# One-layer attention and fp4 feed-forward kernel: the work behind the attention placed in the next block's turns, and diagonal masks of the scores as matrix products

**Profiler page.** How to read it: one execution, slowest core, us unless ns; L and a number is a source line. 1 busy time by engine, 2 the same in 40 slices (tenths; PEclk the granted TensorE clock), 3 DMA queues, 4 the chain that set the end, 5 groups by cost and what they waited for, 6 DMA issues and landing times. The chain is left out here.

```text
span 999.7 us, 50105 instructions
## 1 busy us (share of the span) xinstructions
PE 847.4 (85%) x21425; PEld 636.6 (64%) x21425; DVE 810.9 (81%) x1225; ACT 740.2 (74%) x1374; POOL 289.5 (29%) x1002
## 2 busy tenths in 40 slices
PE   4759999999999999999999999999999973453252
PEld 2416777777777777777777777777777753242242
DVE  4358989889898889898888988898988935689784
ACT  4517989889898989898888989898989852332321
POOL 3362233322232322223233323223322241112211
PEclk9758999999999999999999999999999987675775
DMA  9731112221122211122211122222122000000000
GB/s 241 214 94 50 53 51 58 58 60 54 52 54 56 63 56 55 52 56 58 61 54 53 52 56 61 57 57 53 52 55 63 13 6 0 1 0 0 12 10 21
DMA packets 38970, 54.23 MB, mean 54 GB/s; under 512 B 8921, under 2 KB 30361, under 8 KB 38553
## 3 DMA queue, kind: packets, MB, share of 16 engines
q1 hardware_dynamic: 35840, 48.86, 17.6%
q10 hardware_dynamic: 2912, 2.19, 0.9%
HBM read 44.98 MB, written 5.77 MB: 51 GB/s over the span
## 5 line engine op out<-in xcount | busy, mean ns | idle before, releaser
L647 ACT ACTIVATE et<-banks 128x512 f32<-128x512 f32 x1088 | 645.5, 599 | 79.2 <-PE banks L575 30.4
L575 PE MATMUL banks<-qst,kst 98*32 98x512 bf16 (+3 forms) x4864 | 423.0, 347 | 0.3 <-DMA qst<-shT 0.3
L700 DVE CUSTOM_DVE_ANT_0 masked_scores<-banks,strip 128x1024 bf16<-128x1024 f32 x272 | 333.1, 1225 | 58.0 <-PE banks L528 37.2
L601 PE MATMUL banks<-et,vst 128*32 128x128 f32 x8704 | 349.5, 272 | 7.8 <-ACT o_raw L659 5.5
L705 DVE TENSOR_REDUCE mx<-banks 128x1 f32<-128x1024 f32 x240 | 293.9, 1225 | 34.6 <-PE banks L522 15.3
L601 PEld LDWEIGHTS banks<-et,vst 128*32 128x32 f32 x8704 | 260.6, 109 | 66.9 <-ACT et L647 15.2
L522 PE MATMUL banks<-kst,qst 96*32 96x512 bf16 (+13 forms) x2560 | 189.6, 341 | 13.2 <-DMA qst<-parts_q 7.2
L528 PE MATMUL banks<-kst,qst 96*32 96x512 bf16 (+11 forms) x2496 | 193.5, 348 | 2.4 <-DVE mx L711 2.0
L575 PEld LDWEIGHTS banks<-qst,kst 98*32 98x32 bf16 x4864 | 161.1, 96 | 34.2 <-ACT et L647 2.6
L522 PEld LDWEIGHTS banks<-kst,qst 96*32 96x32 bf16 x2560 | 78.1, 97 | 53.5 <-issue 30.7
L528 PEld LDWEIGHTS banks<-kst,qst 96*32 96x32 bf16 x2496 | 79.0, 98 | 35.8 <-DVE mx L705 3.3
(11 more groups left out here) (141 smaller groups left out, 745.5 us busy)
## 6 DMA issues: line engine op xcount, KB each, us to landing
kst<-parts_k SPq DMA_DIRECT2D x128, 96.0 KB
kst<-parts_k SPq DMA_DIRECT2D x128, 64.0 KB
qst<-parts_q SPq DMA_DIRECT2D x128, 48.0 KB
kst<-parts_k SPq DMA_DIRECT2D x128, 32.0 KB
qst<-parts_q SPq DMA_DIRECT2D x128, 32.0 KB
parts_q<-prt SPq DMA_DIRECT2D x21, 128.0 KB, 4.7
turn_sb<-turn SPq DMA_DIRECT2D x8, 256.0 KB, 8.0
qst<-parts_q SPq DMA_DIRECT2D x128, 16.0 KB
```

The source lines that it names most:

```text
L575: ins = pe.matmul(o[32 * g:32 * g + 32, cols], kst[0:STACK_ROWS, r, v, j], qst[0:STACK_ROWS, r, v, cols], start=(cols.start == 0), stop=(c ...
L601: ins = pe.matmul(pv_bank[32 * x:32 * x + 32, out_cols], vst[:, u % 3, jb, :], et[:, g, 128 * x:128 * x + 128], start=(p == 0), stop=(p == T),
L647: act.activation(et[:, n % ETS, :], piece(m), ACT.Exp, scale=SCALE).then_inc(piece_taken, 1)
L700: dve.tensor_tensor_reduce(out=masked_scores[:, e % SLOTS, :], in0=slot(e), in1=strip[:, at:at + 1024], scale=1.0, scalar=-3.0e38, op0=ALU ...
```

**Timings so far.**

- time, median of 3 runs: 1003.06 us (1002.17 to 1003.11)
- the profiled execution's own time: 1001.47 us
- its span in the profile: 999.7 us
- busy in the span: TensorE / VectorE / ScalarE / GpSimd: 847.4 / 810.9 / 740.2 / 289.5 us
- last copy of the attention's sums (`o_raw`) starts: 815.59 us
- first transpose of the sums in `finish`: 821.67 us

**Reference program.**

```python
Q, K, V = x @ Wq, x @ Wk, x @ Wv                      # split into 16 heads of 8
scores = (Q K^T + u K^T + rel_shift(Q r^T + v r^T)) / sqrt(8)
x = layernorm(x + softmax(scores) V @ Wo + bo)
def fp4(x):                                           # blocks of 16 in the last dimension
    scale = max(max(abs(xb)) / 6, 1e-12)
    return GRID[searchsorted(MID, abs(xb / scale))] * sign(xb) * scale
h = silu(fp4(x) @ fp4(w_gate)^T) * (fp4(x) @ fp4(w_up)^T)
x = layernorm(x + fp4(h) @ fp4(w_down)^T)
```

**Modification.**

`finish` and the class `Fp4` are gone. What they did for a block of 512 queries is a list of stages, and each stage has a place, counted in turns (nine to a unit) from the end of the block's own 16 units. The stages of blocks 0 to 2 run inside the next block's units, the last block's behind the attention (`LAST`). Stages that need a bank take the next of the three that the score pieces use (`ring`), and ScalarE copies each out. The elementwise work of blocks 0 to 2 and of the weights is GpSimd's, that of the last block VectorE's; an fp4 chain is cut into five steps with a place each. Silu is made of Tanh, and the variance by `bn_stats`. The mask of the pieces on the diagonal is added to the scores by TensorE before the exponential; only the seventeenth piece of a unit is still masked by GpSimd. The values trail the scores by six pieces instead of four.

```diff
+    PLACES = {("values", 0): -88, ("values", 1): -52, ("values", 2): -16, ("shifts", 0): 0, ("ez", 0): 1,
+              ("next", 0): 2, ("next", 2): 3, ("values", 3): 21, ("den", 0): 22, ("rden", 0): 24, ("mean", 0): 25,
+              ("mean", 2): 26, ("mean_T", 0): 30, ("wo", 0): 32, ("sum1", 0): 33, ("sum1", 2): 34,
+              ("stats1", 0): 37, ("stats1", 1): 38, ("stats1", 2): 39, ("stats1", 3): 40, ("rstd1", 0): 41,
+              ("norm1", 0): 42, ("norm1", 2): 43, ("x_parts", 0): 47, ("x_scale", 0): 49}
+    PLACES.update({("xq", y, k): 50 + 2 * k for y in (0,) for k in range(5)})
+    PLACES.update({("xq", 2, k): 60 + 2 * k for k in range(5)})
+    PLACES[("xq_T", 0)] = 73
+    PLACES.update({("gate", y): 75 + 2 * y for y in range(TILES)})
+    PLACES.update({("up", y): 76 + 2 * y for y in range(TILES)})
+    PLACES.update({("hid", y): 78 + 2 * y for y in range(TILES)})
+    PLACES.update({("h_parts", 0): 84, ("h_scale", 0): 86, ("h_parts", 2): 90, ("h_scale", 2): 92})
+    PLACES.update({("hq", y, k): 87 + 9 * y + 2 * k - (k == 4) for y in range(TILES) for k in range(5)})
+    PLACES.update({("hq_T", y): 99 + 9 * y for y in range(TILES)})
+    PLACES.update({("down", y): 101 + 9 * y for y in range(TILES)})
+    PLACES.update({("sum2", y): 102 + 9 * y for y in range(TILES)})
+    PLACES.update({("stats2", y): 106 + 9 * y for y in range(TILES)})
+    PLACES.update({("rstd2", 0): 134, ("norm2", 0): 135, ("norm2", 2): 136})
...
+    BANK_STAGES = ("values", "mean_T", "wo", "xq_T", "gate", "up", "hq_T", "down", "w_T")
...
+        def quantize(eng, dst, m, s, width, side, first, ready, count, total, steps):
...
+            if 0 in steps:
...
+                link(eng, eng.tensor_tensor(blocks(a_), blocks(m), wide(inv[:, side, blk], BLK), ALU.mult))
+                eng.tensor_scalar(low, a_, 1.0, HALF_GRID, ALU.min, ALU.add)
+            if 1 in steps:
+                eng.tensor_scalar(c_, a_, 1.0, MIDS_C, ALU.max, ALU.mult)
+                link(eng, eng.tensor_scalar(a_, a_, 1.0, None, ALU.max))
+            if 2 in steps:
+                link(eng, eng.tensor_tensor(a_, c_, a_, ALU.subtract))
+                link(eng, eng.tensor_tensor(a_, c_, a_, ALU.subtract))
+            if 3 in steps:
+                link(eng, eng.tensor_scalar(low, low, HALF_GRID + 1, None, ALU.subtract))
+                link(eng, eng.tensor_tensor(a_, a_, low, ALU.add))
+            if 4 in steps:
+                link(eng, eng.tensor_tensor(blocks(c_), blocks(s), wide(scl[:, side, blk], BLK), ALU.mult))
+                eng.tensor_tensor(dst, a_, c_, ALU.mult).then_inc(ready, count)
...
                 def scores(n):
...
+                        if i0 < 128 * p + 128 <= i0 + QB:
+                            lead = 1 if cut > 0 else 0
+                            for g in range(4):
+                                rows = slice(32 * g, 32 * g + 32)
+                                k0, k1 = (1 - lead, 32) if g == 0 else (0, 32 * g + 32)
+                                at = cut - 1 if g == 0 else cut
+                                ins = pe.matmul(o[rows, at + k0:at + k1], m_ahead[:, rows], eye[:, k0:k1],
+                                                start=False, stop=True, skip_group_check=True)
+                        elif 128 * p == i0 + QB:
+                            ins = pe.matmul(o[0:32, QB - 1:QB], m_ahead[:, 0:32], eye[:, 0:1],
+                                            start=False, stop=True, skip_group_check=True)
...
                 def values(n):
...
-                    pe.wait_ge(piece_taken, piece_use(n) + 1)
-                    pe.wait_ge(masked, masked_by(n))
+                    pe.wait_ge(piece_taken, ring["score", n] + 1)
+                    if p == T:
+                        pe.wait_ge(masked, u + 1)
...
+                def stage(key, b):
+
+                    name, y = key[:2]
+                    if name not in BANK_STAGES:
+                        return
+                    m = ring[key, b]
+                    pe.wait_ge(piece_taken, m - 2)
+                    o = piece(m)
...
+                    elif name in ("gate", "up"):
+                        pe.wait_ge(piece_taken, ring[("xq_T", 0), b] + 1)
+                        pe.wait_ge(piece_taken, ring[("w_T", 2), 0] + 1)
+                        pe.matmul(o[:, 0:INNER], xqT[:, cols(y, 1, C)], wguT[:, int(name == "up"), 0:INNER],
+                                  start=True, stop=True).then_inc(piece_ready, 1)
...
                     for i in range(EXTRA + 1):
                         due = pieces_by(u, i)
...
+                        for key, b in AT.get((u, i), []):
+                            stage(key, b)
...
+                    elif name == "gate":
+                        if b > 0 or y >= 2:
+                            act.wait_ge(hid_done, TILES * b + y - 1)
+                        act.activation(tanh[:, y % 2, :], o[:, 0:INNER], ACT.Tanh, scale=0.5)
+                        act.copy(gate[:, y % 2, :], o[:, 0:INNER]).then_inc(piece_taken, 1)
...
-                def mask(n):
-                    u, p = divmod(n, PIECES)
-                    e = et[:, n % ETS, :]
-                    y = p - TILES * (u // H)
-                    if 0 <= y <= TILES and p < T:
-                        pool.wait_ge(piece_taken, piece_use(n) + 1)
-                        cell = e[0:1, 128 * y - 1:128 * y] if y > 0 else spare[:]
-                        pool.tensor_tensor(cell, zeros[0:1, 0:1], zeros[0:1, 0:1], ALU.add).then_inc(masked, 1)
-                        if y < TILES:
-                            tile = e[:, 128 * y:128 * y + 128]
-                            pool.affine_select(tile, tile, [[1, 128]], ALU.is_ge, 0.0, base=0, channel_multiplier=-1) \
-                                .then_inc(masked, 1)
...
+                def mask(u):
+
+                    n = PIECES * u + T
+                    pool.wait_ge(piece_taken, ring["score", n] + 1)
+                    four = et[:, n % ETS, :].rearrange("p (n c) -> p n c", n=TILES)
+                    pool.affine_select(four, four, [[0, TILES], [-1, 128]], ALU.is_ge, 0.0, base=-2,
+                                       channel_multiplier=1).then_inc(masked, 1)
```

At the start, the copy of the projections by tokens is cut in two, since queries and keys now go to `natq` and the values to `natv`:

```diff
-                        act.copy(nat[:, t, :], banks[:, 6 + t % 2, :]).then_inc(nat_taken, 1)
+                        act.copy(natq[:, t, :, :].rearrange("p n c -> p (n c)"), banks[:, 6 + t % 2, 0:256])
+                        act.copy(natv[:, t, :, :].rearrange("p n c -> p (n c)"), banks[:, 6 + t % 2, 256:512]) \
+                            .then_inc(nat_taken, 1)
```

More of the change, by code:

```diff
@@ L96, in wide @@
     return ap.rearrange("p (n o) -> p n o", o=1).to_broadcast([shape[0], shape[1], n])
[L99 to L133, removed]
 def load_stack(sp, part_k, part_q, u, qst, kst, loaded):
@@ L371, in _, with attention @@
                                                ALU.subtract).then_inc(lo_done[n], 1)
[L373 to L379, removed]
+        attention(nc, ctx, a, out, banks, masks, eye32, natv, natq, early, mx, nshift, xb, part_k, part_q, xb_in,
+                  borow, wguT, wdT, qst, kst, stack_in, urow, strip, no_next, in_rest, fixed_in)
+def attention(nc, ctx, a, out, banks, masks, eye32, natv, natq, early, mx, nshift, xb, part_k, part_q, xb_in,
+              borow, wguT, wdT, qst, kst, stack_in, urow, strip, no_next, in_rest, fixed_in):
+    eye, m_extra, m_ahead = masks[:, 0, :], masks[:, 1, :], masks[:, 2, :]
     def sb(name, shape, dt, scope=ctx):
@@ L413, in attention @@
     w_in = sem("w_in")
-    w_mag_done = sem("w_mag_done")
-    w_sgn_done = sem("w_sgn_done")
+    w_parts = sem("w_parts")
+    w_top = sem("w_top")
     w_scaled = sem("w_scaled")
-    w_signed = sem("w_signed")
     w_quant = sem("w_quant")
-    w_T = sem("w_T")
-    w_chain = sem("w_chain")
+    wo_in = sem("wo_in")
+    half_set = sem("half_set")
+    zs_done = sem("zs_done")
+    ez_done = sem("ez_done")
+    zv_done = sem("zv_done")
+    den_done = sem("den_done")
+    rden_done = sem("rden_done")
+    att_done = sem("att_done")
+    sum_done = [sem(f"sum_done{n}") for n in range(2)]
+    stats_done = [sem(f"stats_done{n}") for n in range(2)]
+    rstd_done = [sem(f"rstd_done{n}") for n in range(2)]
+    norm_done = [sem(f"norm_done{n}") for n in range(2)]
+    x_parts = sem("x_parts")
+    x_scaled = sem("x_scaled")
+    xq_done = sem("xq_done")
+    hid_done = sem("hid_done")
+    h_parts = sem("h_parts")
+    h_scaled = sem("h_scaled")
+    hq_done = sem("hq_done")
+    stored = sem("stored")
+    dve_chain = sem("dve_chain")
+    pool_chain = sem("pool_chain")
     v_zero = sem("v_zero")
@@ new lines, in attention @@
+    AT = {}
+    for b in range(NQ):
+        for name, place in PLACES.items():
+            if b < NQ - 1 or place < 0:
+                AT.setdefault(divmod((EXTRA + 1) * H * (b + 1) + place, EXTRA + 1), []).append((name, b))
+    for name, place in W_PLACES.items():
+        AT.setdefault(divmod(place, EXTRA + 1), []).append((name, 0))
```

(153 more changed lines are left out.)

671 lines of the change are left out of this document (223 added, 448 removed).

**Effect.** New time over old: 0.9633, so faster.

The changed kernel takes 965.74 us (median of 4 runs, 965.11 to 967.5) beside 1002.71 us for the kernel before (1002.17 to 1003.11). The ratio is 0.9633, with a 95% interval from 0.9621 to 0.9646: 37 us faster. The forecast was 949 us, so the direction and the range held and the gain was 17 us smaller than said.

The account below looks back on a forecast made before the run. TensorE was taken to set the attention's pace (busy 196.97 of 200 us), and VectorE's fp4 chains to fill the end at a lowered clock. The terms summed as 1003 - 109 + 55 = 949 us, range 928 to 975 us.

Parts of the forecast that it names:

- The end: Behind the attention: one block without a partner stays, about 75 us, so the 184 us there get 109 us shorter.
- TensorE's price for the stages: In the attention: TensorE takes on stages at 9 us a block, 27 for three, plus 3 for weights and first sums.
- The masks: In the attention: TensorE's diagonal mask products take 0.055 us each, four or five times a unit over 64 units, 14 us.
- Waits in the turns: In the attention: new stages share three score banks with the exponentials, whose engine gets more work; 10 us of waits.
- The feared way to the other side: In the attention: late GpSimd chains hold scores and exponentials, adding 138 us instead of 10, about 1075 us; slower: chance 0.05.
- split copies: At the kernel's start: 1 us added for the split copies.

**Why the forecast was right in direction and 17 us short.**

**Main cause of the result.** What followed the attention fell from 184.1 to 67.9 us, 116 us less, because three of four blocks and the weights' chain are no longer there; the attention grew by 81 us, since TensorE sets its pace and now does their products in it. The difference is the gain, 35 us between the two profiled executions. The windows of the attention show it: length, busy time of TensorE, its weight loads, VectorE, ScalarE and GpSimd, granted clock; first the kernel before, then the changed one, then the kernel before with its diagonal masks moved to TensorE and nothing else changed.

```profile
75.00:815.60 740.60, 727.45 (x20869) 555.76 (x20860) 650.16 (x906) 658.17 (x1168) 221.85 (x939) 1.00 0.20 53
75.00:896.50 821.50, 797.92 (x22205) 616.52 (x22197) 663.51 (x986) 696.70 (x1288) 374.82 (x649) 0.99 0.17 49
75.00:820.81 745.81, 735.43 (x21924) 613.22 (x21924) 648.61 (x905) 658.79 (x1166) 92.92 (x315) 0.99 0.19 53
```

Of the 81 us, 70.5 are more busy time of TensorE and 10.4 more idle time (13.2 us before, 23.6 after). The stretch behind the attention is 67.7 to 68.4 us in each of five variants of the changed kernel, with work in its attention cut, doubled or put back, so the two halves can be judged apart. Three lesser parts of the change, the values six pieces behind the scores, Silu by Tanh and the variance by `bn_stats`, were not tested by themselves.

**The end.** One block without a partner was estimated at 75 us from the durations of its operations. It took 67.9 us. The step held and was 7 us too cautious.

**TensorE's price for the stages: the step that failed.** The prediction charged 9 us a block, at most 10.6, by dividing the busy time of a group by its count: 24.8 us by 64 gave 0.39 us for a gate or up product, 0.145 us for any product of 128 columns. But the count is of recorded instructions. A float32 product is two of them, a transpose one; in the kernel before there were 32 gate and up products, not 64, and 24.8 us by 32 would have given 0.78 us. The prediction also gave the output and down products the transposes' price. The timeline after has 0.89 us for a gate or up product with its gap, 1.04 for the down products of a tile, 1.2 for the output products: 19.3 us a block, twice the charge. Three blocks make 58 us, the last block's first three groups of sums and the weights' transposes about 4: 62 us where 30 was said. TensorE's busy time agrees: of the 70.5 us that it gained in the attention, 8.0 came with the masks alone, which leaves 62.5 for the stages. The runs bear the price out. With each gate and up product of three blocks computed twice the kernel took 980.86 us, 15.1 more than the changed kernel, 0.63 us for each product added. With TensorE's columns and GpSimd's chains of the three blocks both cut it took 936.36 us, 29 less, where 28.2 us of columns had been taken off by the timeline.

The Trainium skill, in "FP8 and Floating Point Precision", section "TensorE Precision Notes", says that true FP32 goes through the array in four passes. 352 columns four times at 2.4 GHz are 0.59 us, an estimate by that page; the trace agrees, with 0.59 us between one product and two.

**The masks.** They were charged 14 us, 0.22 us a unit. In the kernel before, with the masks alone moved to TensorE, the time rose by 5.3 us (ratio 1.0054), and a unit without stages grew by 0.1 to 0.2 us. The mechanism held and the size was two to three times too large. TensorE's busy time in the attention rose by 8.0 us in that run, as most of these products have fewer than 128 columns (at most 32, 64, 96 and 128 in a piece), and its idle time fell by 2.8 us, about the 2.3 us that it had waited for GpSimd's masks. What the prediction passed over is that the masks must leave GpSimd for the stages to fit: with the stages in the turns and the masks back on GpSimd the kernel took 982.58 us, 17 more.

**Waits in the turns.** 10 us were set aside. TensorE's idle time in the attention rose by 10.4 us in the whole change and fell by 2.8 us with the masks alone, so the stages brought about 13 us, if the masks save as much beside them as alone, which was not measured. TensorE's waits for the copy of the sums went from 5.5 to 9.5 us over the attention, and those for VectorE from 3.5 to 10.1 us, where its norm statistics and scales (an fp4 scale on 704 columns takes 1.7 us) go between two maxima.

**The feared way to the other side** was that late chains on GpSimd hold the other engines. With each fp4 chain of three blocks one operation instead of ten, and the hidden values one instead of three, the kernel took 965.23 us, no change. The way is real but stayed closed: when TensorE's part of the stages was cut alone, TensorE stood for 1.0 to 1.1 us once in each block behind GpSimd's hidden values, the granted clock went to 0.50 for about 10 us after one and 7 us after another, and only 19 of the 29 us came out (946.84 us).

The terms side by side: end -109 forecast, -116 measured; TensorE's stages +30 and +62; masks +14 and +5; waits +10 and +13; split copies +1, not seen (GpSimd was at work on the first shift at 72.54 us instead of 73.55). The forecast sums to -54, the parts measured to about -35, the difference of the spans. The missing gain is the one term of TensorE's stages, 32 us too small, softened by masks and end.

**What to carry to other kernels.**

Work moved under a stage that an engine already fills is not hidden there: it is paid in that engine's time. The gain is what the work cost while exposed (here at a low granted clock, one operation waiting for the other), less that time. Price a product by the distance between starts in a timeline, not by the mean of a group, and check how many recorded instructions one call makes. Before work goes to the idle engine, count what its fixed order must already deliver on time; here a change that costs 5 us alone saves 17 beside the other.

**What was not expected of the hardware.**

- Each insertion of a product over the whole array (128*128 in the lines) among those that run four side by side (98*32, 128*32) has a fixed price. One of 8 columns takes 0.32 us from start to start and the group ahead of it 0.10 us more, while 344 further columns cost only 0.47 us. A transpose alone takes 0.25 to 0.30 us, three more 0.29 to 0.34 us together.
- GpSimd's operations on the same 352 columns differ threefold in the changed kernel, and not by the number of inputs. A two-input product takes 0.94 us; with one input, add and multiply take 0.49 us, but min and add 1.40, max alone 1.09 and subtract alone 1.10 (groups of 340 to 470 us: busy, mean ns):

```profile
L572 POOL TENSOR_SCALAR q_low<-q_a 128x352 f32<-128x352 f32 x4 | 5.6, 1402 | 0.3
...
L580 POOL TENSOR_SCALAR q_low<-q_low 128x352 f32<-128x352 f32 x4 | 4.4, 1096 | 0.3
L575 POOL TENSOR_SCALAR q_a<-q_a 128x352 f32<-128x352 f32 x4 | 4.4, 1090 | 0.0
...
L623 POOL TENSOR_TENSOR gate<-gate,tanh 128x352 f32<-128x352 f32 x4 | 3.7, 937 | 0.3
...
L622 POOL TENSOR_SCALAR tanh<-tanh 128x352 f32<-128x352 f32 x4 | 1.9, 487 | 0.0
```

The Trainium skill, in "GPSIMD Engine Reference", section "Engine selection", puts GpSimd about two times slower than VectorE for two-input operations and roughly at line rate for one input. For two inputs the trace is near it: the same product of 352 columns takes 0.94 us on GpSimd and 0.53 us on VectorE, which does it for the last block. For one input it differs by the operations: add and multiply take 0.49 us beside VectorE's 0.34, but max alone takes 1.09 us for 352 columns beside VectorE's 0.52 us for 704.

- With TensorE's part of the stages cut alone, stands of TensorE of 1.09 and 1.08 us were followed by a granted clock of 0.50 for some 10 and 7 us although TensorE had been busy before; a third of 1.03 us was not, and the clock stayed at 1.00. In the changed kernel its stands in the same stretches are 0.7 us at most and the clock stays at 1.00. What decides between the two was not found.
